# Weighted values transposed by DMA through DRAM, and the output projection one chunk later, in a gated cross-attention block

**Trace summary.** How to read it: one execution, slowest core, us unless ns; L and a number is a source line. 1 busy time by engine, 2 the same in 40 slices (tenths; PEclk the granted TensorE clock), 3 DMA queues, 4 the chain that set the end, 5 groups by cost and what they waited for, 6 DMA issues and landing times. The chain is left out here.

```text
span 424.0 us, 6680 instructions
## 1 busy us (share of the span) xinstructions
PE 383.4 (90%) x2230; PEld 208.1 (49%) x2230; DVE 303.2 (72%) x710; ACT 216.8 (51%) x393; POOL 89.5 (21%) x87
## 2 busy tenths in 40 slices
PE   1577789999999999999999999979999999999993
PEld 0344343554545534535545444355755656656552
DVE  4947838858769589488686785258787876976661
ACT  1267346556555565565565556657355454543530
POOL 8606037460330600601504000000110101101000
PEclk9997969999999999999999999999999999999999
DMA  7056659040120300400302200000010110110111
GB/s 214 5 138 156 176 169 344 5 125 0 45 82 2 113 15 2 125 0 15 112 0 68 60 2 2 2 0 2 0 53 0 49 49 0 49 49 0 51 49 53
DMA packets 28526, 25.25 MB, mean 60 GB/s; under 512 B 5888, under 2 KB 27968, under 8 KB 28496
## 3 DMA queue, kind: packets, MB, share of 16 engines
q1 hardware_dynamic: 28352, 24.76, 19.4%
q0 software_dynamic: 144, 0.12, 0.3%
HBM read 15.68 MB, written 9.02 MB: 58 GB/s over the span
## 5 line engine op out<-in xcount | busy, mean ns | idle before, releaser
L708 DVE TENSOR_REDUCE neg_max<-mx_bank 128x2 f32<-128x308 f32 x256 | 106.0, 471 | 18.3 <-PE mx_bank L821 17.3
L544 ACT ACTIVATE probs<-st_bank 128x512 f32<-128x512 f32 x160 | 88.8, 596 | 44.8 <-PE st_bank L838 43.7
L821 PE MATMUL mx_bank<-k_stack,q_stack 126*128 126x308 f16 x256 | 67.3, 304 | 4.3 <-DMA q_stack<-q_scratch 1.8
L131 POOL TENSOR_TENSOR var_eps<-mean_var,eps 128x4 f32<-128x4 f32 x16 | 3.4, 213 | 267.8 <-DVE mean_var L150 267.8
L1350 ACT ACTIVATE n_silu<-n_gate_bank 128x512 f32<-128x512 f32 x48 | 28.6, 596 | 58.5 <-PE n_gate_bank L1441 58.5
L821 PEld LDWEIGHTS mx_bank<-k_stack,q_stack 126*128 126x128 f16 x256 | 23.2, 98 | 59.0 <-DVE neg_max L708 43.0
L1401 DVE SCALAR_TENSOR_TENSOR n_hidden<-n_up_bank,n_silu 128x512 f32<-128x512 f32 x48 | 32.8, 684 | 26.4 <-PE n_up_bank L1441 26.2
L838 PE MATMUL st_bank<-q_stack,k_stack 128*128 128x512 f16 x128 | 45.5, 384 | 1.4 <-ACT probs L544 1.3
L1455 PE MATMUL n_down_bank<-w_d,n_h_hi 128*128 128x256 f16 x192 | 42.9, 273 | 0.9 <-DVE n_h_lo L1381 0.9
L1455 PE MATMUL n_down_bank<-w_d,n_h_lo 128*128 128x256 f16 x192 | 42.8, 273 | 0.0
L852 PE MATMUL pv_bank<-probs,v_main 128*32 128x512 f32 x256 | 34.1, 605 | 0.0
(11 more groups left out here) (124 smaller groups left out, 567.1 us busy)
## 6 DMA issues: line engine op xcount, KB each, us to landing
q_stack<-q_scratch SPq DMA_DIRECT2D x48, 128.0 KB, 2.7
out_dram<-x_sb SPq DMA_DIRECT2D x7, 512.0 KB, 2.9
x_sb<-in_x_dram SPq DMA_DIRECT2D x1, 2560.0 KB, 11.3
q_scratch<-q_hi SPq DMA_DIRECT2D x16, 128.0 KB, 1.7
q_scratch<-q_lo SPq DMA_DIRECT2D x16, 128.0 KB, 2.3
x_sb<-in_x_dram SPq DMA_DIRECT2D x3, 512.0 KB, 5.9
k_stack<-k_scratch SPq DMA_DIRECT2D x12, 77.0 KB, 3.1
wi_gu<-in_w_gate_t_dram SPq DMA_DIRECT2D x1, 768.0 KB, 12.8
```

The source lines that it names most:

```text
L544: act.activation(probs[:, g % 2, slot, :], st_bank[i % 2][:, :], ACT.Exp, scale=EXP_SCALE).then_inc(exp_done, 1)
L708: dve.tensor_reduce(neg_max[:, t, 2 * p:2 * p + 2], mx_bank[m % 3][:, 0:PAIR_KEYS].rearrange("q (r k) -> q r k", r=2), AX.X, ALU.max, nega ...
L821: pe.matmul(mx_bank[m % 3][:, 0:PAIR_KEYS].rearrange("q (r k) -> q r k", r=2), q_stack[0:MAX_ROW, n % 2, p, P * t:P * t + P], keys[0:MAX_R ...
```

**Timings so far.**

| what | value |
|---|---|
| time, median of 3 runs (lowest to highest) | 427.31 us (424.62 to 427.89) |
| profiled execution: its time, its span | 425.93 us, 424.0 us |
| busy share of the span: TensorE, VectorE, ScalarE | 90%, 72%, 51% |
| chunk 3, 148.4 to 176.6 us (28.2 us): busy TensorE, VectorE, ScalarE | 27.64, 21.67, 16.69 us |
| L726, the multiplication in `normalise`, 128x256 | 32 times, 424 ns each |
| last chunk: last copy of `pv_bank`, last residual addition | starts at 275.80, ends at 282.2 us |
| DMA, mean over the span | 60 GB/s; `x_sb` load of 2560 KB lands after 11.3 us |

**Reference program.**

```python
q, k, v = LN(x) @ W_Q + b_Q, ctx @ W_K + b_K, ctx @ W_V + b_V     # split into 16 heads
sim  = where(mask, min, q @ k.T / sqrt(16))
attn = softmax(sim)
x = x + tanh(g_xattn) * ((attn @ v) @ W_O + b_O)
x = x + tanh(g_ffn) * ((silu(LN(x) @ Wg.T) * (LN(x) @ Wu.T)) @ Wd.T)
```

**Modification.** The two transposes of the weighted values are gone. Each group's copy (now four slots of `ou`) is stored to DRAM, and for each half of the heads two transfers gather values and denominators into `numer` and `denom`, which lie as `att_t` does. VectorE divides there: one reciprocal and one multiplication of 128x512 for each half. `divide(c, 0)` stands between the maximum's copy and `xt_low`; `divide(c, 1)`, the output projection and the residual addition run in chunk c+1's loop, in the last chunk at its end.

```diff
-    ou = a_sb("ou", [P, 2, CHUNK])
-    rec = a_sb("rec", [P, 2, TILES, 4])
-    att = a_sb("att", [P, TILES, DIM])
+    ou = a_sb("ou", [P, GROUPS, CHUNK])
+    pv_scratch = nc.dram_tensor("pv_scratch", (2, DT, 2 * HEADS // DT, DH, CHUNK), F32).ap()
+    numer = a_sb("numer", [P, DT, CHUNK])
+    denom = a_sb("denom", [P, DT, CHUNK])
...
+    DIVIDE_AT = 14
+    RESIDUAL_AT = (25, 30)
...
+            def store_values(c, g):
+                sp.wait_ge(pv_sb, GROUPS * c + g + 1)
+                at_least(sp, gathered[g // 2], 32 * (c - 1))
+                sp.dma_start(pv_scratch[c % 2, g // 2, 8 * (g % 2):8 * (g % 2) + 8].rearrange("j d n -> (j d) n"),
+                             ou[:, g, :]).then_inc(values_stored[g // 2], 16)
+            def gather_values(c, t):
+                sp.wait_ge(values_stored[t], 32 * (c + 1))
+                at_least(sp, att_done, DT * (c - 1) + t + 1)
+                heads = pv_scratch[c % 2, t].rearrange("(j e) d n -> e j d n", e=2)
+                for e, part in enumerate((numer, denom)):
+                    sp.dma_start(part[:, t, :], heads[e]).then_inc(gathered[t], 16)
...
-            for c in range(CHUNKS - 1):
-                stack_max(c + 1)
+            for c in range(CHUNKS):
+                store_values(c, 0)
+                store_values(c, 1)
+                gather_values(c, 0)
+                store_values(c, 2)
+                if c + 1 < CHUNKS:
+                    stack_max(c + 1)
+                store_values(c, 3)
                 if c + 2 < CHUNKS:
-                    stack_q(c + 2)
+                    bounce_q(c + 2, 0, 0)
+                    bounce_q(c + 2, 1, 0)
+                gather_values(c, 1)
+                if c + 2 < CHUNKS:
+                    bounce_q(c + 2, 0, 1)
+                    stack_half(c + 2, 0)
+                    bounce_q(c + 2, 1, 1)
+                    stack_half(c + 2, 1)
...
-            def normalise(c, g):
...
+            def divide(c, t):
+                dve.wait_ge(gathered[t], 32 * (c + 1))
+                dve.reciprocal(denom[:, t, :], denom[:, t, :]).then_inc(rec_done, 1)
+                dve.wait_ge(rec_done, DT * c + t + 1)
+                at_least(dve, o_psum, 2 * c)
+                dve.tensor_tensor(att_t[:, t, :], numer[:, t, :], denom[:, t, :], ALU.mult).then_inc(att_done, 1)
...
                         for m in range(MX_STEPS[g - 1], MX_STEPS[g]):
+                            if m == DIVIDE_AT and c:
+                                divide(c - 1, 1)
                             max_tile(c + 1, m)
-                    if g >= 2:
-                        normalise(c, g - 2)
-                normalise(c, 2)
+                            if m in RESIDUAL_AT and c:
+                                residual(c - 1, RESIDUAL_AT.index(m))
...
                 if not last_chunk:
                     max_copy(c + 1)
+                divide(c, 0)
...
-            def norm_transposes(c, g):
...
-            def att_transposes(c, t):
...
-                    if g >= 2:
-                        at_least(pe, x1_done, 2 * c + g - 3)
-                        norm_transposes(c, g - 2)
+                    if g >= 2 and c:
+                        out_project(c - 1, g - 2)
                     maxes(MX)
...
-                att_transposes(c, 0)
                 left_values(c, GROUPS - 1)
                 if c + 2 < CHUNKS:
-                    pe.wait_ge(att_done, GROUPS * c + 3)
                     q_project(c + 2, 0)
                     scores(n, 0)
                     scores(n, 1)
-                    pe.wait_ge(at_sb, DT * c + 1)
                     q_project(c + 2, 1)
-                    norm_transposes(c, 3)
                     scores(n, 2)
                     scores(n, 3)
...
```

More of the change, by code:

```diff
@@ L304, in attention @@
     pv_sb = a_sem("pv_sb")
-    nt_psum = a_sem("nt_psum")
+    values_stored = [a_sem(f"values_stored{t}") for t in range(DT)]
+    gathered = [a_sem(f"gathered{t}") for t in range(DT)]
     rec_done = a_sem("rec_done")
     att_done = a_sem("att_done")
-    at_psum = a_sem("at_psum")
-    at_sb = a_sem("at_sb")
     o_psum = a_sem("o_psum")
@@ L318, in xt_banks @@
         return work if n == 1 else mx_bank[1:]
-    nt_bank = [work[0], work[1], work[0], mx_bank[1]]
     v_banks = [st_bank[0], st_bank[1]]
@@ L369, in stack_half @@
                                  ).then_inc(q_stacked[t], 16)
[L371 to L377, removed]
             def stack_max(n):
@@ L548, in pv_copy @@
                 act.wait_ge(pv_psum, GROUPS * c + g + 1)
[L549 to L555, removed]
+                at_least(act, values_stored[g // 2], 32 * c)
+                act.copy(ou[:, g, :], pv_bank[:, :]).then_inc(pv_sb, 1)
             def prepare_q(n):
@@ L616, in _ @@
                         xt_copy(c + 2, t)
-                at_copy(c, 0)
                 pv_copy(c, GROUPS - 1)
@@ L630, in _ @@
                     exp_tile(c + 1, 3)
-                    at_copy(c, 1)
                     exp_tile(c + 1, 4)
                     continue
-                at_copy(c, 1)
                 if c + 1 < CHUNKS:
@@ L763, in _ @@
                         for m in range(MX_STEPS[g - 1], MX_STEPS[g]):
+                            if m == DIVIDE_AT and c:
+                                divide(c - 1, 1)
                             max_tile(c + 1, m)
-                    if g >= 2:
-                        normalise(c, g - 2)
-                normalise(c, 2)
+                            if m in RESIDUAL_AT and c:
+                                residual(c - 1, RESIDUAL_AT.index(m))
+                if last_chunk:
+                    divide(c - 1, 1)
+                    for u in range(2):
+                        residual(c - 1, u)
                 if not last_chunk:
                     max_copy(c + 1)
+                divide(c, 0)
                 if c + 2 < CHUNKS:
@@ L781, in _ @@
                     dve.tensor_scalar(narrow_flag[:], w_count[:], 0.0, None, ALU.is_equal).then_inc(narrow_set, 1)
-                normalise(c, 3)
                 if last_chunk:
@@ L787, in _ @@
                                                  ALU.mult, ALU.subtract).then_inc(next_lo_done, 1)
-                for u in range(2):
-                    residual(c, u)
+                    divide(c, 1)
+                    for u in range(2):
+                        residual(c, u)
         @block.tensor
@@ L802, in q_project @@
                 pe.wait_ge(xt_lo_done, DT * n + DT)
+                at_least(pe, x1_done, 2 * (n - 3) + t + 1)
                 for k in ks:
@@ L858, in left_values, with out_project @@
                           probs[:, g % 2, 4, :], start=False, stop=True, skip_group_check=True).then_inc(pv_psum, 1)
-            def norm_transposes(c, g):
[L861 to L864, removed]
-            def att_transposes(c, t):
[L867 to L880, removed]
+            def out_project(c, u):
+                at_least(pe, q_lo_done, DT * min(c + 2, CHUNKS - 1) + u + 1)
+                for k in range(DT):
+                    pe.wait_ge(att_done, DT * c + k + 1)
+                    for i in range(2):
+                        q0 = P * (2 * u + i)
+                        last = pe.matmul(work[u][:, DIM * i:DIM * i + DIM], att_t[:, k, q0:q0 + P], wo[:, k, :],
+                                         start=(k == 0 and i == 0), stop=bool(k), skip_group_check=True)
+                last.then_inc(o_psum, 1)
             def v_project(b, parts=(0, 1)):
@@ L994, in _ @@
                     maxes(1)
-                    if g >= 2:
-                        at_least(pe, x1_done, 2 * c + g - 3)
-                        norm_transposes(c, g - 2)
+                    if g >= 2 and c:
+                        out_project(c - 1, g - 2)
                     maxes(MX)
-                pe.wait_ge(att_done, GROUPS * c + 1)
-                norm_transposes(c, 2)
                 main_values(c, GROUPS - 1)
@@ L1015, in _ @@
                     scores(n, 1)
-                    pe.wait_ge(at_sb, DT * c + 1)
                     q_project(c + 2, 1)
-                    norm_transposes(c, 3)
                     scores(n, 2)
                     scores(n, 3)
-                    pe.wait_ge(q_lo_done, DT * (c + 2) + 1)
-                    out_project(c, 0, 0)
                     scores(n, 4)
[L1028 to L1035, removed]
+                elif not last_chunk:
+                    for i in range(ST_PER_GROUP):
+                        scores(n, i)
+                else:
                     pe.wait_ge(wide_found, 2)
@@ L1041, in _ @@
                         x_transposes(CHUNKS, t)
[L1043 to L1060, removed]
+                    for u in range(2):
+                        out_project(c, u)
 def feed_forward(nc, st, sb, sem, out_rows, x_sb, ident, ffn_gate, wi_gu, wi_d, stats, mean_var,
```

**Estimate beforehand.** It took a chain over VectorE and the stacking DMA, not TensorE, to set the pace: 48 us over six chunks, some 7 at the end, less about 4 and some 8, gave 427 + 43 = 470 us, range 430 to 490.

**Effect.** New time over old: 1.2889, so slower.

The changed kernel takes 550.6 us (548.72 to 550.9, 4 runs) against 427.5 us for the kernel before in the same comparison: a ratio of 1.2889, 95% interval 1.2826 to 1.2952. That is 123 us slower.

What follows compares the result with a forecast made beforehand.

Steps and rivals of the forecast that it cites:

- The forecast of 43 us more: Whole kernel: 48 us over six chunks, some 7 us at the end, less about 4 and some 8 us.
- 8 us of slack in the loop: In the chunk loop: spare time that gives back some 8 us of the added cost.
- a chain over VectorE and the stacking DMA: Chunk's end: maximum's copy, split, projection and stacking DMA, 165.80 to 177.66 us, set the pace while TensorE waits for queries.
- The reciprocal: VectorE's division: 16 elements cost about 92 ns beside a fixed start, so 512 take about 3.1 us; called the weakest step.
- Two divisions: One among the reductions, one before the split: each adds about 3.5 us a chunk.
- the normalising that goes: On VectorE: four reciprocals and multiplications a chunk disappear, saving 2.7 us.
- Half a megabyte of gathers ahead of the stacking DMA adds about 1 us: Chunk's end: gathers queued before the stacking DMA lengthen the chain by about 1 us.
- where TensorE has little room: The projection, 3.9 us a chunk, moves out of the wait at the chunk's end into the loop.
- the leaner ends of the last chunks give back about 4 us: Last chunks: their ends have less work, taking about 4 us off the sum.
- 7 us more: At the end: store, gather and division stand before the projection, adding some 7 us.

**Why the prediction was right and wrong.**

The main cause of the slowdown from 427.5 to 550.6 us: in each of six steady chunks the end, from the maximum's copy to the next chunk's first maximum, grew from 11.3 to 19.2 us on average, and the loop behind it from 17.5 to 27.6 us, because reciprocals, gathers and the projection came to stand on the paths that set their length, and because TensorE, which now waits, runs at a lower clock. Taken away one after the other, the 16 reciprocals of 128x512 were worth 59 us, the place of the two gathers ahead of the query transfers in the DMA queue 28 us, and the projection and residual additions in the loop, with the first division ahead of the queries' split, 31 us; that is 118 of 123 us, each with the clock that it costs.

The forecast of 43 us more was 40 us in six chunks and 3 us behind them; measured in the profiles were 107.5 and 15.8 us. The step that failed is what each chunk was said to grow by: the projection in the loop stood in the sum at nothing, the gathers at 1 us, and 8 us of slack in the loop were taken off that aren't there.

- **Slower, and by which engine: right in the outcome; the reading behind it came from one chunk.** It was said that a chain over VectorE and the stacking DMA, not TensorE's work, set the pace at the chunk's end, and that the transposes which go mostly filled a wait there. The wait of 0.46 us that was read is the only one for the queries: in the other five chunks they had landed 0.1 to 0.8 us before TensorE came to the first maximum, and it was busy 169.2 of the 173.0 us of all six. The chain and TensorE's own work were about equally long. So there was little to gain: with all three costs removed and some 22 us of transposes fewer, the six chunks were 2.7 us shorter than before.
- **The reciprocal: right in its length, lucky in its place in the sum.** From 249 ns for 16 elements, 3.1 us was estimated for 512; it took 3.34 us. Two divisions were said to cost about 7 us a chunk, net of the normalising that goes; by the prediction's own numbers, twice 3.8 less 2.7, it would be 4.9. Two reciprocals a chunk added to the kernel before, with nothing taken away, made its six chunks 6.7 us longer each: 13 of them took the kernel from 425.7 to 466.3 us, 3.1 us each, with TensorE waiting 18.5 us for the split and 14.1 us for reductions. Inside the changed kernel 16 cost 59 us, 3.7 each; the granted clock rose from 0.86 to 0.89 without them, but what of the 59 us is the clock's no run separates. The Trainium skill, "VectorE: DVE Perf Modes", section "First, the fixed hardware budget", says that the reciprocal is an iterative division with a repeat count of 8; it gives no time, and no run here shows the count. In the trace it took 6.5 ns an element at this size, where the multiplication of 512 elements beside it took 692 ns in all.
- **"Half a megabyte of gathers ahead of the stacking DMA adds about 1 us": the size was off.** It cost 4.7 us a chunk: with the gathers issued behind the stacking, the kernel without reciprocals went from 491.2 to 463.1 us. The delay of the first maximum itself was 4 us (14.6 to 10.5 us behind the maximum's copy); TensorE then waits 2.6 instead of 6.6 us, and the loop's start is less slow.
- **The projection's move into the loop, "where TensorE has little room": said, and left out of the sum.** Its 16 matmul instructions are 3.9 us a chunk at full clock. At the chunk's end they cost little: in five chunks, that part took 10.5 us without them and 10.4 to 11.5 us with them. In the loop they came nearly in full. With the projection, the residual additions and the first division put behind the loop, the kernel went from 463.1 to 432.1 us: the six loops shrank from 21.8 to 17.4 us on average, of which 1.4 us are the residual additions on VectorE, and the end of the first of the six chunks by 6 us, where the division had waited 4.41 us for its gather.
- **"Slack in the loop some 8 us" and "the leaner ends of the last chunks give back about 4 us": neither showed.** There was no slack: with one reciprocal of 3.34 us added to it, the loop of the kernel before grew from 17.5 to 20.8 us on average. And the last part, from the last copy of the maximum to the end, where 7 us more less 4 us were expected, grew by 15.8 us, of which TensorE waits 7.68 us for the last half's gather and division.
- **The clock: not thought of.** In the kernel before, no wait of TensorE in the six steady chunks was longer than 0.5 us and they ran at a granted clock of 1.00; in the changed kernel they ran at 0.81. Where TensorE had been busy 0.39 us of 5.5, the next 6.3 us ran at 0.52, near the lower of its two levels, 1.2 and 2.4 GHz, and the stretch after it at 1.00. The Trainium skill, "TensorE: Matmul & The Clock Gate", Part 1, says that the throttled level is the default and activity releases it; the trace agrees, at 0.52 behind the wait and 1.00 in the stretch after it. With matmuls of no use put into the three waits of each chunk, the clock of the six chunks went to 0.97 and the time from 550.6 to 524.5 us: at least 26 us are the clock's. They are no fourth cause beside the three sizes above, each of which holds a share of them.

So the sum held the first of three causes at the size that it has in the kernel before, the second at a fifth of its size, and the third and the clock not at all, which is why 43 us were forecast and 123 came.

**What to carry to other kernels.**

Where an engine is busy but a chain sets the pace, work taken from it beside the chain is worth little (2.7 us for some 22 us here), and work moved from there into a full loop costs nearly its whole length; ask of each moved instruction what stood beside it before and what stands beside it now. A transfer without hurry belongs behind the urgent ones in the queue: the order of five lines cost 28 us here. And a wait on TensorE should be priced with the slow matmuls that follow it, not only with its own length.

**What the runs showed of the hardware.**

- VectorE's reciprocal grew with its elements: 249 ns for 16 (read from PSUM), 3,340 ns for 512 in f32 (from SBUF), 6.5 ns an element at this size, against 692 ns for a multiplication of 512.
- Useless matmuls made a kernel faster: with 54 more a chunk, TensorE's granted clock in six chunks rose from 0.81 to 0.97 and the time fell by 26 us.
- Two gathers of 256 KB put the landing of three later 128 KB transfers on the same queue off by about 3 us: the wait for the stacked queries ended 5.3 us after their last issue with the gathers ahead, 2.3 us with them behind (4.9 to 5.5 and 2.2 to 2.3 us over six chunks). The Trainium skill, "DMA: Bandwidth & Descriptors", section "Two DMAs through the same engine are not ordered", says that within one queue of one DMA engine descriptors start in order; the later landing fits that, though no view here shows the start of a descriptor.
